# Opening of cross attention inside the last self-attention group, and inverse softmax denominators applied on GpSimd a batch behind

**Profile.** How to read it: one execution, slowest core, us unless ns; L and a number is a source line. 1 busy time by engine, 2 the same in 40 slices (tenths; PEclk the granted TensorE clock), 3 DMA queues, 4 the chain that set the end, 5 groups by cost and what they waited for, 6 DMA issues and landing times. The chain is left out here.

```text
span 1665.8 us, 26056 instructions
## 1 busy us (share of the span) xinstructions
PE 1464.1 (88%) x10425; PEld 708.0 (42%) x10425; DVE 1084.5 (65%) x2100; ACT 723.9 (43%) x868; POOL 522.6 (31%) x419
## 2 busy tenths in 40 slices
PE   4678786379899999999999999999999877889788
PEld 3345454223333333333333333333433434464647
DVE  8767875676865766656666575666654365767574
ACT  1445442125455455555555555545555211232334
POOL 5112213422553343423434233342430031303130
PEclk9989897689999999999999999999999997999899
DMA  7000000210110110110111011011100000000000
GB/s 124 1 1 1 0 0 21 57 36 21 36 37 21 36 37 21 37 46 22 26 46 37 21 36 38 19 36 46 34 16 3 15 0 7 1 14 1 7 1 14
DMA packets 53379, 40.44 MB, mean 24 GB/s; under 512 B 21128, under 2 KB 48400, under 8 KB 53264
## 3 DMA queue, kind: packets, MB, share of 16 engines
q1 hardware_dynamic: 51376, 38.83, 9.7%
q10 hardware_dynamic: 1888, 0.01, 0.1%
HBM read 21.65 MB, written 1.05 MB: 14 GB/s over the span
## 5 line engine op out<-in xcount | busy, mean ns | idle before, releaser
L1272 ACT ACTIVATE cross_expd<-banks 128x1024 f32<-128x1024 f32 x384 | 387.0, 1024 | 432.0 <-PE banks L1367 430.4
L1384 PE MATMUL banks<-cross_expd,keys 128*64 128x512 f32 (+1 forms) x1664 | 399.5, 603 | 6.8 <-ACT cross_expd L1272 1.0
L1367 PE MATMUL banks<-cross_q_hi,cross_ctx_T 64*128 64x512 f16 x1536 | 301.3, 379 | 5.9 <-DMA cross_q_hi<-cross_max_rows 5.5
L1132 DVE TENSOR_REDUCE cross_part_max<-banks 128x1 f32<-128x512 f32 x256 | 175.8, 687 | 196.4 <-PE banks L1330 195.8
L1367 PE MATMUL banks<-cross_q_lo,cross_ctx_T 64*128 64x512 f16 x1536 | 300.0, 377 | 0.0
L1384 PEld LDWEIGHTS banks<-cross_expd,keys 128*64 128x64 f32 (+1 forms) x1664 | 106.7, 136 | 184.9 <-issue 150.1
L884 POOL TENSOR_TENSOR keys<-keys,context_mean 128x832 f32<-128x832 f32 x32 | 50.6, 1582 | 398.5 <-DVE context_mean L912 398.5
L1133 DVE TENSOR_REDUCE cross_part_max<-banks 128x1 f32<-128x512 f32 x256 | 174.3, 681 | 0.0
L1330 PE MATMUL banks<-cross_ctx_T,cross_q_hi 64*128 64x512 f16 (+1 forms) x1024 | 153.5, 332 | 16.5 <-DVE cross_part_max L1132 6.4
L1137 DVE TENSOR_REDUCE cross_part_max<-banks 128x2 f32<-128x512 f32 x128 | 88.5, 691 | 69.4 <-PE banks L1330 66.8
L888 POOL TENSOR_TENSOR context_rstd<-context_var,minus_half 128x13 f32<-128x13 f32 x32 | 77.7, 2428 | 176.7 <-DVE context_var L918 176.7
(11 more groups left out here) (251 smaller groups left out, 2179.0 us busy)
## 6 DMA issues: line engine op xcount, KB each, us to landing
keys<-in_ctx SPq DMA_DIRECT2D x32, 384.0 KB
cross_q_hi<-keys SPq DMA_DIRECT2D x60, 128.0 KB, 2.4
cross_q_lo<-keys SPq DMA_DIRECT2D x60, 128.0 KB, 2.4
prep_x<-in_x SPq DMA_DIRECT2D x4, 256.0 KB, 4.3
li_a<-in_L_xattn_a_li_w SPq DMA_DIRECT2D x4, 256.0 KB, 4.3
attended<-in_L_ffn_expert_w SPq DMA_DIRECT2D x1, 1024.0 KB, 8.3
cross_q_hi<-cross_max_rows SPq DMA_DIRECT2D x64, 2.0 KB
fin_x<-in_x SPq DMA_DIRECT2D x4, 256.0 KB, 3.0
```

The source lines that it names most:

```text
L1132: nc.vector.tensor_reduce(part_max[:, k, 0:1], bank, AX.X, ALU.max).then_inc(ring_done, 1)
L1272: act.activation(expd[:, e:e + 2, 512 * (j % 2):512 * (j % 2) + 512], two, ACT.Exp, scale=SCORE_SCALE / QUERY_SCALE).then_inc(exp_done, 1)
L1367: last = nc.tensor.matmul(ps[:, SCORE + 2 * k + r, :], ctx_T[rows, slot_of(i), at:at + P], q[rows, slot_of(i), 512 * half:512 * half + 512 ...
L1384: last = nc.tensor.matmul(ps[CY * half:CY * half + CY, SUM, :], ctx_n[0:m, slot_of(i), j, :], expd[0:m, k, 512 * half:512 * half + 512], s ...
```

**Old kernel.**

- time, median of 3: 1668.34 us (1667.85 to 1670.63)
- the profiled execution's own time: 1667.56 us
- its span: 1665.8 us
- busy: TensorE, VectorE, ScalarE, GpSimd: 88%, 65%, 43%, 31% of the span

**Computes.**

```python
x = _ln(xx, ln1_g, ln1_b)
x = x + _mha(x, x, ..., causal=True)        # self-attention, 16 heads of 32
x = _ln(x, ln2_g, ln2_b)
return x + _mha(x, ee, ..., causal=False)   # cross attention to the context
# in _mha:
xn = _ln(x, lnx_g, lnx_b)
yn = _ln(y, lny_g, lny_b)
a = jax.nn.softmax(jnp.einsum('bhsd,bhtd->bhst', q, k) * D ** (-0.5), axis=-1)
o = jnp.einsum('bhst,bhtd->bhsd', a, v)
x_out = x + o @ li1_w + li1_b
h = jax.nn.gelu(_ln(x_out, ln3_g, ln3_b) @ li2_w + li2_b, approximate=False)
return x_out + h @ li3_w + li3_b
```

**Modification.** The opening's work is put into the instruction lists of the last self-attention group and of its tail: queries, transposes, scores and maxima of batch 0, and the transpose of batch 1's context, in a ring of four banks (`Ahead`). The transposed contexts are copied out by ScalarE instead of VectorE. The load of the expert weights moves behind the third context's load, and their quantisation starts a batch later. In cross attention the denominators of batch x - 1 go during batch x through a DMA onto 128 partitions, VectorE's reciprocal, a DMA to DRAM and one that spreads them over 64 partitions for each half, and GpSimd multiplies (`Inverse`); the last batch is done in the finish. The finish has no `inv` any more; `proj` has moved beside the second norm, uses another bank, and its result has three buffers. Several finish buffers share memory with those of cross attention. The diff, cut:

```diff
-        def passes(engine, order, walk, between=lambda x: None):
+        LAST_ON_PE = """turn3 scores0 scores1 hid0 hid1 scores2 hid2 hid3 scores3 mlp turn_probs0 sums0 turn_probs1 sums1
+                        query0 query1 query2 query3 out0 turn_probs2 sums2 out1 turn_probs3 sums3 out2 out3 turned0 turned1 turnq"""
+        LAST_ON_ACT = """turn3 exp0 exp1 hid0 hid1 hid2 hid3 exp2 probs0 exp3 att0 probs1 att1 query0 query1 query2 query3
+                         probs2 att2 probs3 att3 turned0 turned1 turnq"""
+        LAST_ON_DVE = """shift0 shift1 normalise0 shift2 normalise1 shift3 moments4 normalise2 normalise3 means0 apply4 moments5
+                         variances0 apply5 start means1 query0 query1 query2 query3 moments3 turned0 turned1 variances1 long0 apply3"""
+        LAST_ON_POOL = "mask0 mask1 clear power4 mask2 mask3 centre0 power5 scale0 split0 centre1 power3"
+        END_ON_PE = """long0 long1 long2 turn3 long3 hid0 hid1 long4 hid2 long5 hid3 long6 long7 mlp next0 next1
+                       short0 short2 short4 short6 rest0 rest1 rows turnq"""
+        END_ON_ACT = "turn3 hid0 hid1 hid2 hid3 long0 long1 long2 long3 long4 long5 long6 long7 next0 next1 turnq"
+        END_ON_DVE = """long1 long2 long3 long4 long5 long6 long7 moments4 next0 next1 short0 short2 apply4 short4 moments5
+                        short6 rest0 rest1 rows apply5"""
+        END_ON_POOL = "scale1 split1 power4 power5"
+        AHEAD = ("query", "turned", "long", "next", "short", "rest", "rows")
+        ahead = w["ahead"]
...
+        def passes(engine, order, walk, last, end):
 
             walk(stages(" ".join(w for w in order.split() if w.startswith("item")), ("next",)), -1)
             walk(stages(order, ("this", "next")), 0)
             with engine.Fori(0, GROUPS - 2) as g:
                 walk(stages(order, ("before", "this", "next")), g + 1)
-            walk(stages(order, ("before", "this")), GROUPS - 1)
-            between(GROUPS)
-            walk(stages(order, ("before",)), GROUPS)
+            walk(named(last), GROUPS - 1)
+            walk(named(end), GROUPS)
 
         assert GT == 4
 
...
+                        elif stage == "split":
+                            context.split(pool, p, p)
                         else:
                             norms.on_pool(pool, x - 1, 1 if stage == "power4" else 2, w["minus_half"])
 
-                def context_of_0(x):
-
-                    pool.wait_ge(scored, GROUPS * pairs)
-                    pool.wait_ge(rstd_ready, GROUPS * NORMS - 2)
-                    context.clear(pool)
-                    context.normalise(pool, 0, 0)
-                    context.split(pool, 0, 0)
-
-                passes(pool, ON_POOL, walk, context_of_0)
-                context.normalise(pool, 1, 1)
+                passes(pool, ON_POOL, walk, LAST_ON_POOL, END_ON_POOL)
 
             @block.vector
             def _(dve):
...
+class Inverse:
+
+
+    def __init__(self, nc, w, sb, sem):
+        self.nc, self.w = nc, w
+        flat = w["keys"][:, :, :, :, :].rearrange("p q b r t -> p (q b r t)")
+        self.spread = flat[:, 8 * TJ * CY + HS:8 * TJ * CY + HS + 512]
+        self.den = sb("den", [P, 2, 512 // P])
+        self.out = nc.dram_tensor("inverse_rows", (B, 2, 512), F32, kind="Internal").ap()
+        self.den_in, self.den_inv, self.inv_in, self.spread_in, self.scaled = (
+            sem("den_in"), sem("den_inv"), sem("inv_in"), sem("spread_in"), sem("scaled"))
+
+    def row(self, x, half):
+        return self.w["attended"][CY * half:CY * half + 1, x, :]
+
+    def fetch(self, sp, x):
+
+        if x:
+            sp.wait_ge(self.inv_in, 32 * x)
+        for half in range(2):
+            sp.dma_start(self.den[:, half, :], self.row(x, half)).then_inc(self.den_in, 16)
+
+    def invert(self, dve, x):
+
+        dve.wait_ge(self.den_in, 32 * x + 32)
+        self.nc.vector.reciprocal(self.den[:, :, :], self.den[:, :, :]).then_inc(self.den_inv, 1)
+
+    def hand_out(self, sp, x):
+
+        sp.wait_ge(self.den_inv, x + 1)
+        for half in range(2):
+            sp.dma_start(self.out[x, half, :].rearrange("(p c) -> p c", p=P), self.den[:, half, :]).then_inc(self.inv_in, 16)
+        sp.wait_ge(self.inv_in, 32 * x + 32)
+        if x:
+            sp.wait_ge(self.scaled, x)
+        for half in range(2):
+            sp.dma_start(self.spread[CY * half:CY * half + CY, :], self.out[x, half, :].partition_broadcast(CY)).then_inc(self.spread_in, 16)
+
+    def scale(self, pool, x):
+
+        pool.wait_ge(self.spread_in, 32 * x + 32)
+        att = self.w["attended"][:, x, :]
+        pool.tensor_tensor(att, att, self.spread, ALU.mult).then_inc(self.scaled, 1)
 
 
...
+class Ahead:
+
+
+    BANKS = 4
+
+    def __init__(self, nc, w, ps, sb, sem):
...
+    def put(self, pe, kind, k):
+
+        n, bank, beside = self.take("pe", (kind, k))
+        free = n + slots((kind, k)) - self.BANKS
+        if free > 0:
...
+                pe.wait_ge(self.context.parts_ready, x * 2 + 2)
+            last = self.put_turn(k, bank)
+        elif kind == "rows":
+            pe.wait_ge(self.max_ready, 1)
+            last = self.nc.tensor.transpose(bank[0:H // 2, 0:P], self.neg_max[:, :], self.w["ident"][:, :])
+        else:
+            if (kind, k) == ("long", 0):
+                pe.wait_ge(self.done, n)
+            last = self.put_scores((kind, k), bank, beside, 0)
+        last.then_inc(self.filled, slots((kind, k)))
+        if kind in ("turn", "next") and k == 1:
+            pe.wait_ge(self.filled, n + 1)
+            pe.sem_inc(self.context.parts_turned, 1)
...
-        first = turn + query + score[:6] + rest[:1] + [("turn2", 0), ("turn2", 1)] + rest[1:] + score[6:] + rows
...
                 def one_pass(g, last):
                     for i in range(HB):
+                        if g or i:
+                            sp.wait_ge(sum_out, g * HB + i + 1)
+                            inverse.fetch(sp, g * HB + i - 1)
                         if not (last and i >= HB - 2):
                             context.load(sp, g * HB + (i + 2), slot_of(i + 2))
+                            if g == 0 and i == 0:
+                                load_ffn()
+                        if g or i:
+                            inverse.hand_out(sp, g * HB + i - 1)
+                        if not (last and i >= HB - 2):
                             if i % 2 == 0:
                                 place_queries(g * (HB // 2) + i // 2, slot_of(i + 2))
                         if not (last and i == HB - 1):
-                            place_max(g * HB + (i + 1), slot_of(i + 1))
-
-                for g in range(0, PASSES - 1):
-                    one_pass(g, False)
-
-                sp.wait_ge(sum_out, EARLY + 1)
-                for half in range(2):
-                    row, place = denominators(w, half, 0, EARLY)
-                    sp.dma_start(place, row).then_inc(den_in, 16)
-                one_pass(PASSES - 1, True)
-                sp.wait_ge(den_inv, 1)
-                for half in range(2):
-                    row, place = denominators(w, half, 0, EARLY)
-                    sp.dma_start(row, place).then_inc(inv_in, 16)
-                sp.wait_ge(inv_in, 32)
+                            ahead.place_max(sp, g * HB + (i + 1), slot_of(i + 1))
+
+                for g in range(PASSES):
+                    one_pass(g, g == PASSES - 1)
...
+
+                        if not (last and i >= HB - 2):
+                            pool.wait_ge(summed, (g * HB + i) * TJ + HELD)
+                            context.normalise(pool, g * HB + (i + 2), slot_of(i + 2))
+                            context.split(pool, g * HB + (i + 2), slot_of(i + 2))
+                        if g or i:
+                            inverse.scale(pool, g * HB + i - 1)
+                        ternaries(g * HB + i)
...
+                            if j == 3 and x:
+                                inverse.invert(dve, x - 1)
...
-                            if i < 3 and j % 2 == 1 and isinstance(g, int) and g == 0:
-                                compare(6 * i + j // 2)
+                            if 1 <= x <= 3 and j % 2 == 1:
+                                compare(6 * (x - 1) + j // 2)
...
-        OPENING = [t for pair in zip(several("inv", GB), T1 + T2) for t in pair] + several("proj", GT) + [("keep",)]
+        OPENING = several("proj", GT) + [("keep",)] + T1 + T2
         late = lambda e: [("late", e)]
-        BODY = [("moments", 0)] + several("inv", 0, 2) + late(6) + [("apply", 0)] + late(7) + [("turn", 0), ("logits",)] + several("hid", FT) + late(8) + [("mlp",)]
-        BODY += [("moments", 1)] + several("inv", 2, 5) + [("apply", 1)] + several("inv", 5, 6) + [("turn", 1), ("next",)] + several("inv", 6, GB)
+        BODY = [("moments", 0)] + late(6) + [("apply", 0)] + late(7) + [("turn", 0), ("logits",)] + several("hid", FT) + late(8) + [("mlp",)]
```

(151 more changed lines are left out.)

233 lines of the change are left out of this document (146 added, 87 removed).

**Forecast.** The prediction took VectorE as the limit from self-attention's end to the first scores and had TensorE busy for 462.86 of 466 us inside cross attention; 1668.3 - 27 - 20 + 3 = 1624.3 us, range 1606 to 1641 us.

**After the run.** The kernel now needs 3.0% less time.

The changed kernel takes 1618.1 us, the median of four runs (1614.86 to 1620.87), against 1668.09 us before, also of four: a ratio of 0.9696, 95% interval 0.9671 to 0.9722. The profiled execution took 1614.86 us, the fastest of the four, so the 52.7 us between the two profiled spans are some 3 us more than the 50.0 us between the medians.

What follows compares the result with a forecast made beforehand.

Steps and rivals of the forecast that it cites:

- The opening, predicted at 27 us: Between self-attention's end and batch 0's first scores: VectorE's work mostly fits the tail, which grows about 9 us; 27 of 36 us go.
- Cross attention, predicted at 3 us lost: In cross attention: GpSimd's multiplication is off the path, the later context load can reach it; 3 us allowed for all batches.
- The fear in the prediction: In cross attention: late context load holds VectorE, then TensorE, 2 us in each of 32 batches; 1685 us, slower at 0.04.
- The finish, predicted at 20 us: In the finish: 34.0 us of TensorE matmuls and 21.3 us of VectorE multiplications go, for 20 us gained.
- Both terms: In the finish's matmuls: 8.5 us in its opening counted in full, and 45% of the other 25.5 us, 11.5 us.

**Why the prediction was right, and where its sum was not.**

The kernel went from 1668.09 to 1618.1 us, and 1624 us had been predicted, in the range of 1606 to 1641 us. Two causes carry the 52.7 us between the two profiled spans: the opening of cross attention no longer stands by itself between two stages (26.5 us), and the finish has 28.3 us less, 17.9 us of it because the next group's projection now fills TensorE's waits for the norms, and 10.4 us because the inverses are gone.

**The opening, predicted at 27 us.** The step was that VectorE's work for batch 0's maxima fits into the idle time of self-attention's last tail, which would grow by about 9 us. The tail grew by 7.9 us and the first scores came 26.5 us earlier. The mechanism was mostly right: with the same instructions placed behind the tail instead of among it, the first scores started 18.1 us later. The other 8.4 us were not overlap with VectorE's idle time. 5.4 us of them came from starting the opening before the stage's end: before, the next stage's engines started only when GpSimd had finished the second context, 3.6 us after the tail's last copy had ended. The other 3.0 us are a shorter opening, from its first matmul to the first scores (31.1 us before, 28.0 us behind the tail), in which VectorE had 3.0 us less to do; that copies went to ScalarE, as the prediction said, fits this and was not tested alone.

**Cross attention, predicted at 3 us lost, measured 2.1 us.** The small number hides two larger ones. The fear in the prediction, that the load of the context behind the previous batch's sums would hold VectorE, came true, only at about 0.5 us in every second batch instead of 2 us in each: VectorE waited 7.0 us in 14 waits for that load. With the load alone moved back ahead of the fetch, an odd batch went from 28.79 to 28.44 us and cross attention from 959.6 to 951.4 us. So the late load cost 8.2 us, and the rest of the change gained 6.1 us there. Batch by batch, 4.5 us of that are in batches 0 to 3 (134.0 us before, 129.5 us with the load first), over which the quantisation of the expert weights now starts a batch later, and 1.8 us in batches 6 and 15. That the quantisation is the cause in the first four was not tested, and the cause in the other two is open. GpSimd's multiplications, 40.5 us, and VectorE's reciprocals cost nothing that a batch's length shows once the load is early: the odd batches are then back at 28.4 us. The Trainium skill says in "DMA: Bandwidth & Descriptors", under "Rules for kernel authors", to issue a DMA early and wait on it late so that the fixed cost overlaps; the trace agrees, at 0.35 us in the odd batch just named, for a load issued 3.7 us later (1.86 us behind the copy of the sums instead of 1.84 us ahead of it).

**The finish, predicted at 20 us, measured 28.3 us.** The step was that the removed matmuls of the inverses, 34.0 us, return in full in the opening of the finish (8.5 us) and to 45% behind it (11.5 us). Both terms were too large, and a third was missing. With the inverses gone and the next group's projection left in its old place, the finish took 353.9 us instead of 364.3 us: the removal returned 10.4 us of the 34.0, and not 20. It gave 6.1 us up to the end of the first projection, although 4.5 us of transposes of expert weights left that part too: TensorE was idle there for 3.8 us instead of 1.2 us, and the first projection took 8.87 us at a granted clock of 0.81 instead of 7.21 us at 1.00. Behind the first projection it gave 4.4 us, with 24.5 us of matmuls gone and those transposes, 3.4 us there, come in. The inverses had filled the time in which TensorE waits for VectorE's norms; without them the waits for normalised rows rose from 23.1 to 37.7 us, the granted clock behind the first projection fell from 0.94 to 0.90, and the matmuls behind the waits grew longer, those of the hidden layer for instance from 812 to 918 ns.

Moving the projection into these waits, which the prediction named nowhere as a gain, gave the other 17.9 us of the finish. Behind the first projection TensorE's idle time fell from 63.2 to 56.6 us, what it was before the change, and the busy time of the same 1604 matmuls from 274.3 to 262.6 us; the waits ahead of the second norm's transposes, 4.6 or 4.7 us in each of the three groups that have a next group to project, were gone. The move brought a bank of its own and other waits, and no run has it without the removal, so 17.9 us is its worth behind the removal. The errors offset each other, 9.6 us too much for the removal and nothing for the 17.9 us of the move: that the time came out 6 us from the forecast is in part luck.

The Trainium skill has a rule on the clock, in "TensorE: Matmul & The Clock Gate", under "What's actually happening": the throttled clock is the default, and activity releases it. The trace agrees: with the projection in its old place and the waits longer, the mean granted clock of the same 1604 matmuls was 0.90 instead of 0.93, and their busy time 274.3 instead of 262.6 us.

**TensorE or VectorE.** The finish also lost 21.3 us of VectorE's multiplications, to which the prediction gave no price of their own. The kernel before without them, with the matmuls kept, was some 8 us faster by its runs and had a finish 4.2 us shorter by its profile. So pricing TensorE alone was nearly right, but part of the 10.4 us of the removal is VectorE's; how much is not shown more closely.

**What to carry to other kernels.**

Work that sits in waits for another engine is cheap, and its removal returns little until something from the critical stretch is moved into the gap: here 34.0 us of removed matmuls returned 10.4 us, and the move behind it 17.9 us. When a later stage's start depends on nothing of the last tail, begin it inside that stage's block: overlap gave 18.1 us, and not waiting for the slowest engine at the boundary about 5 us more. When small transfers are added to a queue, put the load that the next batch needs ahead of the wait that they need: here the order alone was worth 8.2 us of cross attention.

**What was not expected of the hardware.**

Taking work from TensorE made other matmuls longer. With the inverses gone and the projection in its old place, the 128x512 matmuls that follow the second norm (`next`) took 1061 ns on average instead of 710 ns, and the granted clock of the stretch behind the first projection was 0.90 instead of 0.94 (count | busy us, mean ns | idle before; the kernel before, then this one):

```profile
L1788 PE MATMUL banks<-fin_n,next 128*128 128x512 f32 x8 | 5.0, 710 | 0.0
```

```profile
L1896 PE MATMUL banks<-fin_n,next 128*128 128x512 f32 x8 | 7.7, 1061 | 0.0
```

The average of 710 ns mixes the two levels of the clock. In the kernel before, six of the eight ran at a granted clock of 1.00 (2.4 GHz), in 592 to 595 ns, behind waits of about 1 us; the two of the last group ran at 0.50 (1.2 GHz), in 1061 ns, behind a wait of 4.6 us. With the projection back all eight stood behind waits of 4.6 or 4.7 us and took 1061 ns. So where 24.5 us of matmuls went and 3.4 us of transposes came, TensorE's busy time fell by only 11.0 us (285.3 to 274.3 us).
